# Three masks built on GpSimd instead of loaded, and the weights of x, B, C and dt in one transfer instead of three

## The chip, the cores and the metric

The kernel runs on all 8 cores of one Trainium2 chip, four on each die. Every core has its own sequence of the batch of eight, holds all weights for itself, and exchanges nothing with the others. The time is the device time in microseconds of the slowest core. Before the change the median of 3 runs is 175.28 us (174.84 to 175.37).

## The reference, cut to what matters

One layer: a Mamba-2 block and a mixture of experts, each between two layer norms, with residuals. Per core it is a sequence of 512 tokens of width 256, in float32.

```python
x = x + _layernorm(attn(_layernorm(x)))          # the block of which the start is changed here
x = x + _layernorm(ffn(_layernorm(x)))           # 16 experts, top 4, and a shared expert

# attn:
zxbcdt = u @ W_in                                # 256 x 1156
z, xBC, dt = jnp.split(zxbcdt, [512, 512 + 640], axis=-1)
dt = jax.nn.softplus(dt + dt_bias)
xBC = jax.nn.silu(causal_dwconv(xBC, conv_w, conv_b))
x, B, C = jnp.split(xBC, [512, 576], axis=-1)
y, _ = ssd(x * dt[..., None], -exp(A_log) * dt, B, C, 32)   # scan with masks of the lower triangle
y = (y + x * D) * silu(z)
return (y * rsqrt(mean(y * y) + eps) * norm_w) @ W_out
```

W_in has 1156 columns: 0 to 511 for z, 512 to 1023 for x, 1024 to 1151 for B and C, 1152 to 1155 for dt.

## The kernel before, in words

The program is written out by hand for each engine, with semaphores between them; every engine works through its own list in order.

**Matrix products.** Each float32 operand is split into a high part, rounded to the type fp32r, and a low part, the rest; a product is three matmuls, high by high, low by high and high by low (`three`, L1170 to 1174). So a weight has to be loaded, rounded (win_hi) and subtracted (win_lo) before TensorE can use it.

**The loads at the start.** SyncE issues, in this order: the input x_in in two halves (L326), the four column parts of W_in (L327 to 328), the mask causal (L329), w_o, the router's weights and index. The four parts are, by `W_IN_PARTS` (L28), the columns of B, C and dt (part 0, 132 columns), the first half of x (part 1, 256 columns), the second half (part 2), and z (part 3, 512 columns); each has a semaphore of its own. ScalarE issues `small` and the identity `ident` (L508 to 509), and later the mask `later` (L546). W_in is laid out with row k*128+p in partition p, so each part is 256 rows in memory.

**The first stage.** VectorE takes the statistics of the first half of x_in (`in_stats`), ScalarE the root; x_norm is then transposed on TensorE with `ident` (`turn_input(0)`, L1177, L1181) into a PSUM bank, and ScalarE copies it out as xt_hi (`high_x`, L537). Until then TensorE works off matmuls whose result nobody uses (`keep_warm`, L1186). Meanwhile GpSimd waits for part 0 and makes its win_hi (`high_win_first`, L393) and its win_lo (`split_win(0)`, L401), then the two small copies for dt (L409, L410). TensorE then goes through a fixed order (L1226 to 1243):

```python
pe.wait_ge(sem("win_hi_first"), 1)
pe.wait_ge(sem("xt_hi_done"), 1)
project_bc(0, win_hi, xt_hi, True, False)
turn_input(1)
pe.wait_ge(sem("win_lo_done"), 1)
project_bc(0, win_lo, xt_hi, False, False)
```

after which the rest of B, C and dt follows for both halves of the tokens, then the four heads of x (`project`, from L1273), which need win_lo of parts 1 and 2, and then z. win_hi of parts 1 to 3 is made by ScalarE (`high_win`, L516 to 519): part 1 ahead of the second `high_x`, part 2 behind it, part 3 after two results of the convolution. GpSimd follows with their win_lo. When all four are done, SyncE begins to load the experts' weights into the same space.

**The masks.** `ident` is also used for all later transposes. `causal` is read by GpSimd in `masks` (L425) and by VectorE at L843; `later` is copied by GpSimd to `later_r` in fp32r (L413) and is the weight of `log_decay` on TensorE (L1258).

**GpSimd before the first wait.** It sets constants and zeroes c_act, comb_hi, comb_lo and first_expert (L373 to 388). Nothing of that is needed in the first stage but the constants.

Of the kernel before, what the change touches and what calls it, by code (L numbers as in the profile page):

```python
# [9 lines left out]
D_INNER = HEADS * HEAD_DIM  # L10
# [4 lines left out]
P = 128  # L15
# [9 lines left out]
W_IN_COLS = 2 * D_INNER + 2 * STATE + HEADS  # L25
DT_COL = W_IN_COLS - HEADS

W_IN_PARTS = [slice(2 * D_INNER, W_IN_COLS), slice(D_INNER, 3 * D_INNER // 2), slice(3 * D_INNER // 2, 2 * D_INNER), slice(0, D_INNER)]  # L28
X_PARTS, Z_PART = (1, 2), 3
WARM_UP, MORE, AT_ROOT, FILL = 8, 2, 1, 3  # L30


# [44 lines left out]
def raw_parts(c):  # L77

    every = slice(0, P)
    if c != SHARED_CHUNKS - 1:  # L80
        return [(every, every, w_cols(c))]
    filled, down_cols = slice(P - LAST_ROWS, P), slice(D_OFF, D_OFF + D_MODEL)
    return [(rows, filled, down_cols) for rows in (slice(0, P - LAST_ROWS), filled)] + [(every, every, slice(G_OFF, U_OFF))]
# [35 lines left out]
def sandwich_kernel(nc, x, w_in, w_out, small_d, gates_w, moe_w, ident_d, causal_d, later_d, index_d, out):  # L119
    F32, F32R, U32 = mybir.dt.float32, mybir.dt.float32r, mybir.dt.uint32  # L120
    ALU, ACT, AX = mybir.AluOpType, mybir.ActivationFunctionType, mybir.AxisListType
# [4 lines left out]
    def sem(name):  # L126
        if name not in sems:
            sems[name] = whole.enter_context(nc.semaphore(name))
        return sems[name]
# [5 lines left out]
    def f32(ap):  # L135
        return ap.bitcast(F32)

    def alloc(name, shape, dt=F32):
        return whole.enter_context(nc.sbuf_tensor(name, shape, dt))

    def by_head(ap):
        return ap.rearrange("p (h l) -> p h l", h=HEADS)

    def over(ap, n):

        return ap.unsqueeze(2).to_broadcast([ap.shape[0], ap.shape[1], n])

    def tokens(q):
        return slice(q * P, (q + 1) * P)

    def heads_of(q):
        return slice(q * HEADS, (q + 1) * HEADS)
# [4 lines left out]
    def steps_of(i):  # L157
        return slice(i * PAIR, (i + 1) * PAIR)
# [5 lines left out]
    with whole:  # L164
# [2 lines left out]

        ident = alloc("ident", [P, P])
        causal = alloc("causal", [P, P])
        later = alloc("later", [P, P])  # L170
        later_r = alloc("later_r", [P, P], F32R)
        ones = alloc("ones", [P, 1])
        rows_r = [alloc(f"rows_r{i}", [P, P], F32R) for i in range(2)]
# [35 lines left out]
        seg_hi = alloc("seg_hi", [P, QS, SEQ], F32R)  # L209
# [90 lines left out]
        def expert_rows(r):  # L300

            first = r * P // I_MOE
            cut = min((first + 1) * I_MOE - r * P, P)
            parts = [(slice(0, cut), first)]
            return parts + ([(slice(cut, P), first + 1)] if cut < P else [])
# [7 lines left out]
        def low_done(c):  # L313

            if c == DVE_LOW:
                return sem("w_lo_done_dve"), 1
            return sem("w_lo_done"), c + (c < DVE_LOW)

        with nc.Block() as block:
            @block.sync  # L320
            def _(sp):
                w_in_v = w_in.rearrange("(k p) n -> p k n", p=P)
                x_v = x.rearrange("(q p) d -> p q d", p=P)

                for i in range(2):
                    sp.dma_start(x_in[:, steps_of(i), :], x_v[:, steps_of(i), :]).then_inc(sem(f"x_loaded{i}"), 16)  # L326
                for i, cols in enumerate(W_IN_PARTS):  # L327
                    sp.dma_start(win_raw[:, :, cols], w_in_v[:, :, cols]).then_inc(sem(f"win_loaded{i}"), 16)
                sp.dma_start(causal[:], causal_d).then_inc(sem("causal_loaded"), 16)  # L329
                sp.dma_start(w_o[:], w_out.rearrange("(h p) n -> p h n", p=P)).then_inc(sem("wo_loaded"), 16)  # L330
                sp.dma_start(rw_raw[:], gates_w.rearrange("(k p) e -> p k e", p=P)).then_inc(sem("rw_loaded"), 16)
                sp.dma_start(index[:], index_d).then_inc(sem("index_loaded"), 16)

                def load_raw(c):

                    if c >= RAW_SLOTS:
                        sp.wait_ge(*low_done(c - RAW_SLOTS))
                    for dst_rows, src_rows, cols in raw_parts(c):
                        sp.dma_start(raw[c % RAW_SLOTS][dst_rows, cols], moe_w[c, src_rows, cols]).then_inc(sem(f"raw_loaded{c % RAW_SLOTS}"), 16)


                sp.wait_ge(sem("win_lo_done"), len(W_IN_PARTS))
                for c in range(RAW_SLOTS):
                    load_raw(c)

                for c in range(RAW_SLOTS, W_SLOTS + RAW_SLOTS):
                    load_raw(c)
                sp.wait_ge(sem("comb_t_done"), 1)
                sp.dma_start(comb_dram, comb_t[:]).then_inc(sem("comb_stored"), 16)
                load_raw(W_SLOTS + RAW_SLOTS)  # L350
                sp.wait_ge(sem("comb_stored"), 16)

                def load_spread(r):
                    if r >= SPREAD_SLOTS:

                        sp.wait_ge(sem("weighted_done"), r - SPREAD_SLOTS + 1)
                    for rows, e in expert_rows(r):
                        sp.dma_start(spread[r % SPREAD_SLOTS][rows, :], comb_dram[e:e + 1, :].to_broadcast(
                            [rows.stop - rows.start, SEQ])).then_inc(sem(f"spread_loaded{r % SPREAD_SLOTS}"), 16)

                for r in range(1, ROUTED_CHUNKS):
                    load_spread(r)
                    if W_SLOTS + RAW_SLOTS + r < CHUNKS:
                        load_raw(W_SLOTS + RAW_SLOTS + r)
                for q in range(QS):
                    sp.wait_ge(sem("final_done"), q + 1)
                    sp.dma_start(out[tokens(q), :], final[:, q, :]).then_inc(sem("out_stored"), 16)
                sp.wait_ge(sem("out_stored"), 16 * QS)

            @block.gpsimd  # L370
            def _(pool):
# [8 lines left out]
                    last = nc.gpsimd.memset(f32(rows_r[i][:, i * STATE:(i + 1) * STATE]), 1.0)  # L380
                last.then_inc(sem("constants_set"), 1)
                pool.wait_ge(sem("constants_set"), 1)
                nc.gpsimd.memset(c_act[:], 0.0)
                nc.gpsimd.memset(f32(comb_hi[:]), 0.0)
                nc.gpsimd.memset(f32(comb_lo[:]), 0.0)
# [23 lines left out]
                        nc.gpsimd.tensor_copy(wdt_both[:, :, 0:HEADS], win_hi[:, :, DT_COL:])  # L409
                        nc.gpsimd.tensor_copy(wdt_both[:, :, HEADS:], win_lo[:, :, DT_COL:]).then_inc(sem("wdt_done"), 1)  # L410

                pool.wait_ge(sem("later_loaded"), 16)
                nc.gpsimd.tensor_copy(later_r[:], later[:]).then_inc(sem("later_r_done"), 1)  # L413
                pool.wait_ge(sem("rw_loaded"), 16)
                nc.gpsimd.tensor_copy(rw_hi, rw_raw[:]).then_inc(sem("rw_hi_done"), 1)

                def masks(q):

                    if q == 0:
                        pool.wait_ge(sem("a_lo_done"), 1)  # L420
                        pool.wait_ge(sem("causal_loaded"), 16)

                        pool.wait_ge(sem("warm"), 4)
                    for dst, part in ((seg_hi, a_hi), (seg_lo, a_lo)):
                        last = nc.gpsimd.tensor_tensor(by_head(dst[:, q, :]), causal[:].unsqueeze(1).to_broadcast([P, HEADS, P]), over(f32(part[:, heads_of(q)]), P), ALU.mult)  # L425
                    last.then_inc(sem("seg_built"), 1)
# [50 lines left out]
                for q in range(1, QS):  # L477
                    masks(q)
# [27 lines left out]
            @block.scalar  # L506
            def _(act):
                act.dma_start(small[:], small_d).then_inc(sem("small_loaded"), 16)  # L508
                act.dma_start(ident[:], ident_d).then_inc(sem("ident_loaded"), 16)
                nc.scalar.preload_act_table_set("natural_log_exp_and_others")  # L510
                act.wait_ge(sem("small_loaded"), 16)
                nc.scalar.activation(aneg[:], alog_row, ACT.Exp).then_inc(sem("a_exp_done"), 1)
# [2 lines left out]

                def high_win(i):  # L516
                    cols = W_IN_PARTS[i]
                    act.wait_ge(sem(f"win_loaded{i}"), 16)
                    nc.scalar.activation(win_hi[:, :, cols], win_raw[:, :, cols], ACT.Copy).then_inc(sem("win_hi_done"), 1)

                act.wait_ge(sem("rows_zero"), 1)
# [13 lines left out]
                def high_x(i):  # L535
                    act.wait_ge(sem("xt_filled"), i + 1)
                    nc.scalar.activation(xt_hi[:, :, half_of(i)], p_xt_norm[i][:].rearrange("p (k n) -> p k n", k=KD), ACT.Copy).then_inc(sem("xt_hi_done"), 1)  # L537
# [5 lines left out]
                scale_x_odd(1)  # L543
                high_win(1)
                high_x(1)
                act.dma_start(later[:], later_d).then_inc(sem("later_loaded"), 16)  # L546
                high_win(2)

                def conv_start(o, m):
# [218 lines left out]
            def _(dve):  # L768
# [69 lines left out]
                for o, back in ((2, 1), (3, 1), (2, 2), (3, 2), (4, 1), (2, 3), (4, 2), (3, 3), (4, 3)):  # L838
                    older_tap(o, o - 1, back)

                dve.wait_ge(sem("causal_loaded"), 16)
                dve.wait_ge(sem("cb_filled"), 1)
                nc.vector.tensor_tensor(cb[:], p_cb[:].rearrange("p (q l) -> p q l", q=QS), causal[:].unsqueeze(1).to_broadcast([P, QS, P]), ALU.mult).then_inc(sem("cb_done"), 1)  # L843

# [324 lines left out]
            def _(pe):  # L1169
# [14 lines left out]
                def keep_warm(n):  # L1184
                    for i in range(n):
                        last = nc.tensor.matmul(bank[7][:], seg_hi[:, 0, 0:P], seg_hi[:, 0, :], start=True, stop=True)  # L1186
                    last.then_inc(sem("warm"), 1)
# [4 lines left out]
                keep_warm(MORE)  # L1192
                pe.wait_ge(sem("rs0_done"), 1)
                keep_warm(AT_ROOT)
                pe.wait_ge(sem("ident_loaded"), 16)
                turn_input(0)
                keep_warm(FILL)

# [442 lines left out]
```

## Time and profile before

| | |
|---|---|
| median of 3 runs | 175.28 us (174.84 to 175.37) |
| the profiled execution's own time | 175.11 us |
| span of its slowest core, core 2 | 173.3 us |
| spans of all cores | 171.8 to 173.3 us |
| TensorE matmul busy in core 2 | 166.5 us, 96% of the span |
| VectorE, ScalarE, GpSimd busy | 61%, 55%, 49% |
| mean granted TensorE clock, by core | 0.992 to 1.000 |
| loaded from HBM | 18.86 MB |

The span is the time from the first to the last instruction of a core. The profiled execution's time is 1.8 us longer than the span; that lies around it. All times inside the profile are counted from the start of the span. The landing of a transfer is its issue plus the time that the profile gives to landing.

### The profile page before, as it was taken

What the parts mean: (1) busy time and instruction counts of PE and PEld (TensorE: products, weight loads), DVE (VectorE), ACT (ScalarE), POOL (GpSimd) and SP (SyncE); (2) the same over time, 40 slices, a digit from 0 to 9 for tenths busy, and PEclk for the clock granted to TensorE, in tenths of its full rate; (3) what the DMA queues carried; (4) which work ended last, traced back from release to release, by engine and by line L of the source; (5) the groups of instructions that cost most, each with busy time, mean ns of one, the idle gap of its engine ahead of it and who ended that gap; (6) DMA issues with size and microseconds to landing.
All of it is one profiled execution on the core that took longest, in us unless ns stands there. A gap on an engine that the chain in (4) does not pass through costs nothing.

```text
span 173.3 us, 2931 instructions; the slowest of 8 cores (171.8 to 173.3 us)
## 1 busy us (share of the span) xinstructions
PE 166.5 (96%) x1032; PEld 146.6 (85%) x1032; DVE 106.1 (61%) x239; ACT 94.6 (55%) x177; POOL 85.1 (49%) x82
## 2 busy tenths in 40 slices
PE   6999999999999999999999999999999999999990
PEld 5587877998999999988888888888888888889980
DVE  1738996966747579465776644444444555546584
ACT  3368999978833552684446444444444444443341
POOL 7353999996925400375464444444444444440022
PEclk9999999999999999999999999999999999999997
DMA  3980250002332310065856888965645678220003
GB/s 108 192 265 6 68 208 0 2 2 89 98 81 75 116 65 0 4 154 139 284 169 152 193 157 148 222 156 175 172 156 143 158 148 143 91 61 4 2 0 121
DMA packets 11215, 19.61 MB, mean 113 GB/s; under 512 B 1840, under 2 KB 4784, under 8 KB 11200
## 3 DMA queue, kind: packets, MB, share of 16 engines
q1 hardware_dynamic: 10768, 19.27, 43.1%
q10 hardware_dynamic: 432, 0.15, 0.4%
q8 instruction: 8, 0.13, 0.4%
q14 instruction: 7, 0.06, 0.2%
HBM read 18.86 MB, written 0.56 MB: 112 GB/s over the span
## 4 chain that ended last, share of the span: by engine, by line
PE 89%; DVE 3%; DMA 2%; POOL 2%; issue 1%; POOLq 0%; ACT 0%; DVEq 0%
PE bank L1172 16%; PE bank L1173 16%; PE bank L1174 16%; PE bank L1509 6%; PE bank L1510 6%; PE bank L1511 6%; PE bank L1374 4%; DMA x_in<-in_x 2%; PE bank L1334 2%; PE bank L1186 2%; PE bank L1319 2%; PE bank L1312 1%; POOL win_lo L450 1%; PE bank L1357 1%; PE bank L1181 1%
## 5 line engine op out<-in xcount | busy, mean ns | idle before, releaser
L450 POOL TENSOR_TENSOR w_lo<-win_raw,w_hi 128x768 fp32r<-128x768 f32 x15 | 27.7, 1849 | 34.8 <-ACT w_hi L620 33.5
L713 ACT ACTIVATE seg_hi<-bank 128x512 fp32r<-128x512 f32 (+2 forms) x36 | 18.1, 503 | 48.1 <-DVE bank L1078 48.1
L450 POOL TENSOR_TENSOR win_lo<-win_raw,win_hi 128x768 fp32r<-128x768 f32 (+1 forms) x12 | 21.6, 1801 | 23.3 <-ACT win_hi L620 22.6
L1091 DVE TENSOR_TENSOR seg_lo<-bank,seg_hi 128x512 fp32r<-128x512 f32 (+1 forms) x34 | 19.8, 581 | 17.2 <-ACT seg_hi L713 16.9
L1075 DVE TENSOR_TENSOR weighted<-bank,spread 128x512 f32<-128x512 f32 (+1 forms) x24 | 15.5, 647 | 22.0 <-ACT bank L703 21.3
L1172 PE MATMUL bank<-xt_hi,win_hi 128*128 128x512 f32 (+1 forms) x78 | 27.9, 358 | 0.1
L1173 PE MATMUL bank<-xt_lo,win_hi 128*128 128x512 f32 (+1 forms) x78 | 27.5, 353 | 0.0
L1174 PE MATMUL bank<-xt_hi,win_lo 128*128 128x512 f32 (+1 forms) x78 | 27.5, 353 | 0.0
L1172 PE MATMUL bank<-xt_hi,w_hi 128*128 128x512 f32 (+1 forms) x72 | 25.7, 357 | 0.0
L1173 PE MATMUL bank<-xt_lo,w_hi 128*128 128x512 f32 (+1 forms) x72 | 25.2, 350 | 0.0
L1174 PE MATMUL bank<-xt_hi,w_lo 128*128 128x512 f32 (+1 forms) x72 | 25.2, 350 | 0.0
L1078 DVE TENSOR_TENSOR bank<-weighted,bank 128x512 f32<-128x512 f32 (+2 forms) x36 | 20.8, 577 | 5.9 <-ACT weighted L701 3.4
L703 ACT ACTIVATE bank<-bank 128x512 f32<-128x512 f32 (+1 forms) x24 | 13.1, 548 | 11.9 <-PE bank L1174 11.9
L1509 PE MATMUL bank<-w_hi,seg_hi 128*128 128x256 f32 x60 | 16.8, 280 | 0.0
L1511 PE MATMUL bank<-w_hi,seg_lo 128*128 128x256 f32 x60 | 16.8, 279 | 0.0
L1510 PE MATMUL bank<-w_lo,seg_hi 128*128 128x256 f32 x60 | 16.7, 278 | 0.0
L1174 PEld LDWEIGHTS bank<-xt_hi,win_lo 128*128 128x128 f32 x78 | 14.7, 188 | 2.2
L1172 PEld LDWEIGHTS bank<-xt_hi,win_hi 128*128 128x128 f32 x78 | 14.6, 188 | 2.2 <-DVE seg_lo L1091 0.3
L1173 PEld LDWEIGHTS bank<-xt_lo,win_hi 128*128 128x128 f32 x78 | 14.7, 188 | 1.7
L1174 PEld LDWEIGHTS bank<-xt_hi,w_lo 128*128 128x128 f32 x72 | 13.6, 188 | 1.8
L1172 PEld LDWEIGHTS bank<-xt_hi,w_hi 128*128 128x128 f32 x72 | 13.6, 189 | 1.6
L1173 PEld LDWEIGHTS bank<-xt_lo,w_hi 128*128 128x128 f32 x72 | 13.6, 189 | 1.5
(226 smaller groups left out, 358.3 us busy)
## 6 DMA issues: line engine op xcount, KB each, us to landing
win_raw<-in_moe SPq DMA_DIRECT2D x27, 384.0 KB, 4.0
spread<-comb_scratch SPq DMA_DIRECT2D x7, 256.0 KB, 4.7
spread<-comb_scratch SPq DMA_DIRECT2D x4, 224.0 KB, 4.5
spread<-comb_scratch SPq DMA_DIRECT2D x4, 192.0 KB, 4.9
spread<-comb_scratch SPq DMA_DIRECT2D x4, 160.0 KB, 3.6
x_in<-in_x SPq DMA_DIRECT2D x2, 256.0 KB, 4.3
win_raw<-in_W_in SPq DMA_DIRECT2D x2, 256.0 KB, 6.9
win_raw<-in_W_in SPq DMA_DIRECT2D x1, 512.0 KB, 8.8
```

The lines of the kernel that those rows point to most:

```text
L450: nc.gpsimd.tensor_tensor(w_lo[slot_of(c)][:, w_cols(c)], raw[c % RAW_SLOTS][:, w_cols(c)], f32(w_hi[slot_of(c)][:, w_cols(c)]), ALU.subtr ...
L703: nc.scalar.activation(p_g[b][:, cols], p_g[b][:, cols], ACT.Silu).then_inc(sem("silu_g_done"), 1)
L713: nc.scalar.activation(h_hi[h_slot(s)][rows, cols], hidden_bank(s)[rows, cols], ACT.Copy).then_inc(sem("h_hi_done"), 1)
L1075: nc.vector.tensor_tensor(weighted[b][:, cols], p_g[b][:, cols], spread[r % SPREAD_SLOTS][:, cols], ALU.mult).then_inc(sem("weighted_done" ...
L1078: nc.vector.tensor_tensor(hidden_bank(s)[rows, cols], weighted[b][rows, cols], hidden_bank(s)[rows, cols], ALU.mult).then_inc(sem("hidden_ ...
L1091: nc.vector.tensor_tensor(dst, hidden_bank(s)[rows, cols], f32(h_hi[h_slot(s)][rows, cols]), ALU.subtract).then_inc(sem("h_lo_done"), 1)
L1172: nc.tensor.matmul(dst, lh, rh, start=start, stop=False)
L1173: nc.tensor.matmul(dst, lh, rl, start=False, stop=False)
L1174: return nc.tensor.matmul(dst, ll, rh, start=False, stop=stop)
L1509: nc.tensor.matmul(dst, hh[:, tokens(q)], hi, start=(s == (0, EARLY)[q // PAIR] and q % PAIR == 0), stop=False, skip_group_check=True)
L1510: nc.tensor.matmul(dst, hh[:, tokens(q)], lo, start=False, stop=False, skip_group_check=True)
L1511: last = nc.tensor.matmul(dst, hl[:, tokens(q)], hi, start=False, stop=(s in (EARLY - 1, FIRST_ROUTED - 1, LAST_HALVES[q // PAIR][1])), sk ...
```

## The change

The three mask transfers go (`ident`, `causal`, `later`), and with them the tile `later` and the copy at L413. GpSimd makes the three masks with affine_select from a tile of ones, after the constants and ahead of the four memsets. The tile of ones is the first 128 columns of seg_hi, which VectorE sets at the start (`first_set`) for the matmuls of `keep_warm`. Columns 512 to 1155 of W_in, parts 0, 1 and 2, come in one transfer: 644 columns, so 2576 bytes of each of the 256 rows. Parts 0 to 2 now wait for that one semaphore; the work on them, high_win_first, split_win and high_win, stays cut in the same parts.

```diff
+W_IN_LOADS, LOAD_OF = [slice(D_INNER, W_IN_COLS), slice(0, D_INNER)], (0, 0, 0, 1)
...
-                for i, cols in enumerate(W_IN_PARTS):
+                for i, cols in enumerate(W_IN_LOADS):
                     sp.dma_start(win_raw[:, :, cols], w_in_v[:, :, cols]).then_inc(sem(f"win_loaded{i}"), 16)
-                sp.dma_start(causal[:], causal_d).then_inc(sem("causal_loaded"), 16)
...
                 pool.wait_ge(sem("constants_set"), 1)
+                pool.wait_ge(sem("first_set"), 1)
+                all_ones = f32(seg_hi[:, 0, 0:P])
+                nc.gpsimd.affine_select(ident[:], all_ones, [[-1, P]], ALU.is_equal, 0.0, base=0, channel_multiplier=1).then_inc(sem("ident_set"), 1)
+                nc.gpsimd.affine_select(causal[:], all_ones, [[1, P]], ALU.is_ge, 0.0, base=0, channel_multiplier=-1).then_inc(sem("causal_set"), 1)
+                nc.gpsimd.affine_select(later_r[:], all_ones, [[-1, P]], ALU.is_ge, 0.0, base=-1, channel_multiplier=1).then_inc(sem("later_r_done"), 1)
                 nc.gpsimd.memset(c_act[:], 0.0)
...
-                pool.wait_ge(sem("later_loaded"), 16)
-                nc.gpsimd.tensor_copy(later_r[:], later[:]).then_inc(sem("later_r_done"), 1)
...
-                        pool.wait_ge(sem("causal_loaded"), 16)
+                        pool.wait_ge(sem("causal_set"), 1)
...
-                act.dma_start(ident[:], ident_d).then_inc(sem("ident_loaded"), 16)
...
-                    act.wait_ge(sem(f"win_loaded{i}"), 16)
+                    act.wait_ge(sem(f"win_loaded{LOAD_OF[i]}"), 16)
...
-                act.dma_start(later[:], later_d).then_inc(sem("later_loaded"), 16)
...
-                pe.wait_ge(sem("ident_loaded"), 16)
+                pe.wait_ge(sem("ident_set"), 1)
```

## Rows read from the trace of the kernel before

**Rows 1.** Spans and mean granted clock of cores 0, 1, 2, 6.

```profile
core 0: 172.0 us, clock 0.996
core 1: 173.0 us, clock 0.995
core 2: 173.3 us, clock 0.993
...
core 6: 173.1 us, clock 0.997
```

**Rows 2.** Timeline, cores 0, 1, 2: start us, us, line, idle before and releaser.

```profile
11.36 0.78 ACT L552 ACTIVATE conv<-bank,small 128x512 f32<-128x512 f32 x1 [0.55 <-PE bank L1218]
...
12.38 0.78 ACT L552 ACTIVATE conv<-bank,small 128x512 f32<-128x512 f32 x1 [0.72 <-PE bank L1218]
...
12.77 0.78 ACT L552 ACTIVATE conv<-bank,small 128x512 f32<-128x512 f32 x1 [0.80 <-PE bank L1218]
```

**Rows 3.** Chain that ended last, core 2, 0 to 14 us: start, length.

```profile
0.73 4.05 DMA x_in<-in_x
...
9.56 0.43 PE bank L1218 x2
...
10.81 0.47 PE bank L1218 x4
```

**Rows 4.** Issues of core 2's first stage: KB each, us from issue to landing.

```profile
x_in<-in_x SPq DMA_DIRECT2D x1, 256.0 KB, 4.6
...
ident<-in_ident ACTq DMA_DIRECT2D x1, 64.0 KB, 3.9
...
win_raw<-in_W_in SPq DMA_DIRECT2D x1, 132.0 KB, 5.4
...
win_raw<-in_W_in SPq DMA_DIRECT2D x1, 256.0 KB, 7.5
...
win_raw<-in_W_in SPq DMA_DIRECT2D x1, 512.0 KB, 8.8
...
w_o<-in_W_out SPq DMA_DIRECT2D x1, 512.0 KB, 9.4
```

**Rows 5.** Timeline of core 2's SyncE queue: start and length of the four issues.

```profile
1.74 2.00 SPq L328 DMA_DIRECT2D win_raw<-in_W_in  x4
```

**Rows 6.** Timeline of core 2's GpSimd, to 12 us.

```profile
1.56 0.95 POOL L383 MEMSET c_act<- 128x1024 f32 x1
...
3.64 0.19 POOL L388 MEMSET first_expert<- 1x128 f32 x1
...
7.20 0.40 POOL L393 CAST win_hi<-win_raw 128x264 fp32r<-128x264 f32 x1 [3.36 <-DMA win_raw<-in_W_in]
...
8.62 0.19 POOL L410 CAST wdt_both<-win_lo 128x8 fp32r<-128x8 f32 x1
10.48 1.29 POOL L401 TENSOR_TENSOR win_lo<-win_raw,win_hi 128x512 fp32r<-128x512 f32 x1 [1.67 <-ACT win_hi L519]
```

**Rows 7.** Timelines, GpSimd and TensorE, of cores 0, 1, 6 in turn.

```profile
7.21 0.41 POOL L393 CAST win_hi<-win_raw 128x264 fp32r<-128x264 f32 x1 [3.37 <-DMA win_raw<-in_W_in]
...
8.75 0.66 PE L1181 MATMUL bank<-ident,x_norm 128*128 128x128 f32 x4 [0.30 <-DVE x_norm L794]
...
7.95 0.40 POOL L393 CAST win_hi<-win_raw 128x264 fp32r<-128x264 f32 x1 [4.12 <-DMA win_raw<-in_W_in]
...
9.71 0.71 PE L1181 MATMUL bank<-ident,x_norm 128*128 128x128 f32 x4 [0.69 <-DVE x_norm L794]
...
7.51 0.40 POOL L393 CAST win_hi<-win_raw 128x264 fp32r<-128x264 f32 x1 [3.67 <-DMA win_raw<-in_W_in]
...
9.26 0.72 PE L1181 MATMUL bank<-ident,x_norm 128*128 128x128 f32 x4 [0.79 <-DVE x_norm L794]
```

**Rows 8.** DMA of core 2, 20.5 to 24.3 us: the experts' first weights.

```profile
DMA packets 428, 1.18 MB, mean 311 GB/s; under 512 B 48, under 2 KB 48, under 8 KB 427
```

**Rows 9.** Timeline of core 2: GpSimd's copy of the mask later.

```profile
18.56 0.30 POOL L413 CAST later_r<-later 128x128 fp32r<-128x128 f32 x1
```

More of the change, by code:

```diff
@@ L169, in sandwich_kernel @@
         causal = alloc("causal", [P, P])
-        later = alloc("later", [P, P])
         later_r = alloc("later_r", [P, P], F32R)
@@ L839, in _ @@
                     older_tap(o, o - 1, back)
-                dve.wait_ge(sem("causal_loaded"), 16)
+                dve.wait_ge(sem("causal_set"), 1)
                 dve.wait_ge(sem("cb_filled"), 1)
```

## The prediction

> **What bounds the kernel now.** I read the spans of the cores first. They differ by 1.5 us, between 171.8 and 173.3 [rows 1]. Then, in the timeline of each core, I look for the point after which all of them run alike. It is the end of the projection of B and C, when ScalarE starts the first convolution (L552): at 11.36 us in core 0, 12.38 in core 1, 12.77 in core 2 [rows 2]. Taken from the spans this leaves 160.6 us in each of the three. So from there on the kernel is one stretch of the same length, with TensorE busy 96% of the span, and what decides which core is slowest, and what this change can touch, is the first 11 to 13 us. A delay at L552 appears in full at the end.
>
> The chain of waits of core 2 tells what fills that stage. It begins with x_in, 4.05 us to the landing at 4.78; statistics, root and transposes follow, until TensorE comes to the first matmuls of B and C (L1218) at 9.56 [rows 3]. No piece of the chain is a weight: part 0 of W_in was there at 7.1 and GpSimd had its high part ready at 7.60 [rows 6]. In core 6 alone GpSimd's high part, 7.51 + 0.40, came after the transposed x, and little. The granted clock matters in this stage too. In core 2 two matmuls of 256 columns take 0.43 us at 9.56, and four take 0.47 at 10.81 [rows 3]: the first is the 1.2 GHz level, the second the 2.4 GHz level, and TensorE had been on keep_warm matmuls and transposes in between. In core 0 the four transposes at this place take 0.66 [rows 7], so its clock rose earlier; that is part of why core 2 is the slowest.
>
> After these matmuls TensorE goes on with turn_input(1), and that waits for x_norm: TensorE was idle 0.30 us in core 0, 0.69 in core 1, 0.79 in core 6 [rows 7], and not at all in core 2. That idle time is the slack which a late weight may use up first.
>
> **The masks.** The three affine_selects stand at about 1.5 us, ahead of c_act's memset [rows 6]. I see no such row. Bounds: a memset or cast of 128x128 is the floor, about 0.2 to 0.30 [rows 9]; the ceiling is the two-input operation over 128x512, 1.29 us [rows 6], for a quarter of the elements. I take a quarter of that, 0.32, since select reads and writes each element once. So three take 1.0 us, between 0.6 and 3.9. ident is needed at 7.0 us and is there at 1.9, at worst 2.9. The memsets, which ended at 3.8, end at 4.8, at worst 7.7. What covers them is GpSimd's idle time of 3.36 us before L393 [rows 6], and it becomes longer if the weights land later. Cost 0; if the ceiling held, 0.5 us for a landing as before, nothing for a landing after 7.7. The wait for first_set costs nothing: that memset of VectorE is one of the first instructions, and its end lies before GpSimd's 1.5. The copy of later goes: 0.30 us of GpSimd at 18.56 [rows 9], in front of masks(0), which waits for VectorE's a_lo anyway. Gain 0. The issue of later on ScalarE's queue lay beside a running activation: 0 again. causal is in place 15 us before its first reader.
>
> The three mask transfers are 64 KB each. causal and later landed behind or beside nothing that the first stage waits for: 0. ident was issued on ScalarE's queue between the two halves of x_in and landed at about 5.1, between their landings [rows 3, 4]. It is a ninth of the 576 KB that x_in and ident are together. Half 0 of x_in landed after a stream of 2 us, so up to 0.2 us could come back there; the floor is nothing, because x_in's transfers differ between cores by more than that. I take 0.1 and set it against the rounding of the rest.
>
> **The weights.** Here is the cost. Landings in core 2: x_in's second half at 1.2 + 4.6 = 5.8; the four parts were issued 0.5 us apart from 1.74 [rows 5], so part 0 landed at 7.1, part 2 at 2.75 + 7.5 = 10.2, part 3 at 3.28 + 8.8 = 12.1, w_o at 4.29 + 9.4 = 13.7 [rows 4]. One transfer with parts 0 to 2 has one semaphore, so GpSimd's cast of part 0 waits for 659 KB (644 columns x 4 x 256 rows) and not for 135 KB.
>
> When does it land? The ceiling is 10.2 minus a little for the ident packets, 10.0: the same bytes, as slowly as now. The floor goes by the expert weights, rows of 3 KB, which came at 311 GB/s [rows 8]: 659 KB take 2.1 us, from 5.8 to 7.9. The nearest row to a transfer of long pieces of W_in is part 3: 256 rows of 2048 bytes, and it landed 1.9 us after part 2, where part 2 with the same number of rows at half the length took about 1.7 after part 1. So a row costs nearly the same whatever its length, and the merged transfer has 256 rows where there were 768. I take: the first bytes of each row as now, that is part 0's landing, then the remaining 2048 bytes of each row at part 3's pace, 1.9 us, and 0.2 off for the rows and the ident packets saved. That is part 0's landing + 1.7, 8.8 us in core 2.
>
> From the landing to the first matmul of B and C go 0.06 + 0.40 (the cast) + 0.05 us, and the two matmuls and the entry of turn_input(1) take 0.43 more. So turn_input(1) can start at the landing + 0.95, which is the start of L393 + 2.6, against its start now [rows 6, 7]:
>
> - core 0: 7.21 + 2.6 = 9.8 against 8.75: 1.05 late. Span 172.0 becomes 173.0.
> - core 1: 7.95 + 2.6 = 10.55 against 9.71: 0.85 late. 173.0 becomes 173.85.
> - core 2: 7.20 + 2.6 = 9.8, and it started behind the two matmuls anyway, at 9.56 + 0.43 = 9.99 [rows 3]: 0 late. 173.3 stays.
> - core 6: 7.51 + 2.6 = 10.1 against 9.26: 0.85 late. 173.1 becomes 173.95.
>
> Read the same way the four other cores lose 0.7 to 1.1 us and end between 172.8 and 173.4. Less the 0.1 us of ident's place, the slowest core's span goes from 173.3 to 173.9: **+0.6 us**. It is that little because the core which was last, core 2, is the one with cover. The shift doesn't grow on the way: win_lo of part 0 and the dt copies end 1.6 us after the cast begins [rows 6], ahead of their turn on TensorE; win_lo of part 1 then ends at the landing + 3.0 (1.29 us for it [rows 6]), and the first head of x is reached on TensorE at the landing + 3.5 (0.95, and 2.55 from turn_input(1) to L552 as in core 0: 8.75 to 11.36 [rows 2, 7]). That margin, 0.5 us, is the next thing to be late. win_hi of part 1 on ScalarE stands ahead of the second high_x, but it starts at the landing and takes 0.62, while the transposes that high_x needs end 1.6 after the landing. The expert weights are issued later by the same shift, and they have 5 us of other work on TensorE before them.
>
> The Trainium skill, "DMA: Bandwidth & Descriptors", section "Why a DMA increments its semaphore by 16 and not by 1", says that up to 16 DMA engines work on one transfer, finish independently, and are counted by the semaphore. By this rule the merged transfer is as late as its slowest engine, which speaks for the ceiling of 10.0 rather than the floor, and against this change at all.
>
> **The rivals.**
>
> *B, the long wait.* The three parts land together when part 2 did. In core 0 turn_input(1) would start at 10.0 + 0.95 = 10.95 against 8.75, 2.2 us late, in core 2 1.1 late. The slowest core comes to 174.4 to 175.5 by its own landing: +1.1 to +3, I say +2, 177.3 us. For it: the parts' bytes are the same, and every part of W_in came slower than w_o. Against it: 1.7 us for part 2 and 1.9 for part 3 with twice the bytes.
>
> *C, the weights stream at full pace.* At 311 GB/s from 5.8 us they land at 7.9; TensorE's slack in cores 0, 1 and 6 and the cast hide nearly all of it, the slowest core loses nothing: 175.2. For it: w_o, 512 rows of 1 KB, landed 1.6 us after part 3, and the expert weights. Against it: part 0, 135 KB, needed 1.3 us after x_in. The Trainium skill, "DMA: Bandwidth & Descriptors", section "Bandwidth", has 341 GB/s for 1 MB and 138 for 64 KB and advises large transfers; by its larger figure the 659 KB are an estimated 1.9 us, a landing at 7.7.
>
> *D, the other side: x_in comes sooner.* ident's rows on the second queue lie in the stretch of x_in. If they, and not the bytes, make half 0 land at 4.78 in core 2 and so put its L552 1.4 us behind core 0's [rows 2], then the slow cores gain up to 0.9, the part that the clock doesn't explain, at the head of the chain; after a loss of 0.2 for the weights this is -0.7 us, 174.6. It decides from the point where the x chain gains more than the slack is overdrawn. Against it: all cores had the same ident transfer, and most were not late.
>
> *E, the clock.* In a core like core 2 TensorE has an empty stretch before its first B and C matmuls while it is still at 1.2 GHz. If the rise is put off by 3 us, each us of matmuls in it costs half a us more: +1.5 on top, 177.3. For it: core 2 rose only between 9.56 and 10.81 us [rows 3]. Against it: the gap there is nearly 0 for a landing at 8.8.
>
> That the change doesn't do what it says isn't a case: the DMA and the wait are plain.
>
> **How the numbers follow.** The profiled execution took 175.11 us, 173.3 of span and 1.8 around it; the median of the runs is 0.17 above. So forecast A is 175.28 + 0.6 = 175.9. Chances: A 0.41, B 0.17, C 0.22, D 0.12, E 0.08. 0.3% is 0.5 us, about what a measurement can tell from no change; A lies just beyond it at 175.8 and counts three fifths as slower, two fifths as same. Slower: 0.25 + 0.17 + 0.08 and 0.02 of C, 0.52. Same: 0.16 of A and 0.19 of C, 0.35. Faster: D and 0.01 of C, 0.13. The range leaves out most of D and the upper part of B and E: 174.9 to 177.5. A alone would be 175.5 to 176.4.
>
> **What will show it.** L393 should start at about 8.8 us in a core like core 2, and 1.5 to 1.8 later than now in every core; its releaser stays the DMA. TensorE should have an idle time before L1218 whose releaser is POOL's win_hi at L393, in most cores. L552 should start at 12.3 to 13.1 in the slowest cores, and span less L552 should still be 160.6. The affine_selects should be three rows of some 0.3 us at 1.6 to 2.6. A landing before 8 shows C, after 9.7 B, x_in in before 4 in all cores D. Wrong altogether it would be if the 160.6 us behind L552 changed, or if GpSimd reached the cast later than the landing.

## The result

The changed kernel takes 178.07 us (median of 7 runs, 177.79 to 179.4) against 175.28. The ratio of the two sets of executions is 1.0176, 95% interval 1.0152 to 1.0200: slower by 1.8% (the two medians alone would give 1.6%). The prediction was 175.9 us with a range up to 177.5, so it had the sign and not the size: 2.8 us were lost where 0.6 were forecast. Executions in which cores of a die ran at a clock of 0.9 or less, which happens to every kernel here and adds some 20 us, are left out of all times, spans and medians below.

Every core is slower, and all of them have a lower mean clock. These are the spans and clocks of the changed kernel's cores, the counterpart of [rows 1]:

```profile
core 0: 175.9 us, clock 0.990
core 1: 175.9 us, clock 0.988
core 2: 175.5 us, clock 0.986
core 3: 175.2 us, clock 0.990
core 4: 175.9 us, clock 0.990
core 5: 175.9 us, clock 0.986
core 6: 175.6 us, clock 0.989
core 7: 177.7 us, clock 0.987
```

The profiled execution took 179.4 us and is the slowest of the seven. Core 7 ends late for a reason of its own: its last three stores take 3.2 us from issue to landing (median), where the last two of core 2 need 1.8. So the readings below go by core 0 and core 2 where they can.

The timeline of core 0 answers to [rows 2, 6, 7] (start, length, idle time before and what ended it):

```profile
1.65 0.29 POOL L384 TENSOR_SCALAR_AFFINE_SELECT ident<-seg_hi 128x128 f32<-128x128 f32 x1
1.91 0.29 POOL L385 TENSOR_SCALAR_AFFINE_SELECT causal<-seg_hi 128x128 f32<-128x128 f32 x1
2.15 0.29 POOL L386 TENSOR_SCALAR_AFFINE_SELECT later_r<-seg_hi 128x128 fp32r<-128x128 f32 x1
...
7.05 0.60 ACT L538 ACTIVATE xt_hi<-bank 128x512 fp32r<-128x512 f32 x1 [0.72 <-PE bank L1181]
...
9.77 0.40 POOL L397 CAST win_hi<-win_raw 128x264 fp32r<-128x264 f32 x1 [5.09 <-DMA win_raw<-in_W_in]
10.22 0.51 PE L1218 MATMUL bank<-xt_hi,win_hi 128*128 128x256 f32 x2 [2.51 <-POOL win_hi L397]
...
10.57 0.60 PE L1181 MATMUL bank<-ident,x_norm 128*128 128x128 f32 x4
...
14.30 0.78 ACT L552 ACTIVATE conv<-bank,small 128x512 f32<-128x512 f32 x1 [1.98 <-PE bank L1218]
```

The transposed x was ready at 7.65, and TensorE had nothing to do for 2.51 us until GpSimd's cast of the weights of B and C, which itself began at 9.77, when the merged transfer was there. turn_input(1) starts at 10.57 instead of 8.75 [rows 7], 1.8 us late. But L552 starts at 14.30 instead of 11.36 [rows 2], 2.9 us late. The stretch between these two, 2.61 us before, takes 3.73 now, with the same instructions in it. The windows of TensorE in core 0 say why (stretch and its length, busy time and matmuls, granted clock, DMA share, GB/s):

```profile
8.00:10.20 2.20, 0.00 (x0) 1.00 0.92 296
10.20:11.20 1.00, 0.98 (x7) 1.00 0.89 265
11.40:13.60 2.20, 2.20 (x14) 0.59 0.24 62
13.80:15.00 1.20, 1.20 (x7) 0.50 0.00 0
15.40:16.50 1.10, 1.10 (x8) 1.00 0.00 0
```

From 8.0 to 10.2 TensorE is empty, and some 1.5 us after it has begun to work again its clock stands at half, 1.2 GHz instead of 2.4. At 15.4 it is whole again. In the profile of before, such windows give 1.00 in every core from 0 to 20 us.

The chain of waits of core 7, against [rows 3], names the new head of the path: the weights, no more x_in.

```profile
1.80 8.83 DMA win_raw<-in_W_in
10.63 0.05 issue
10.69 0.41 POOL win_hi L397
11.10 0.04 issue
11.14 0.50 PE bank L1218 x2
11.65 0.44 PE bank L1181 x4
12.08 0.63 PE bank L1218 x4
12.71 0.85 PE bank L1223 x4
13.56 0.85 PE bank L1218 x4
```

One can see the clock in it: four matmuls of L1218 take 0.63 us at 12.08 and 0.85 at 13.56; in [rows 3] four of them took 0.47.

The loads of core 0 and then of core 2, against [rows 4] (size, us from issue at 1.8 to landing):

```profile
win_raw<-in_W_in SPq DMA_DIRECT2D x1, 644.0 KB, 7.9
...
win_raw<-in_W_in SPq DMA_DIRECT2D x1, 644.0 KB, 8.4
```

That is 9.7 and 10.2 us. L397 gives the landing of each core: between 9.3 and 10.6 over the eight. It is about the time at which part 2 alone used to land: 10.2 in core 2 [rows 4, 5], and 10.6 on average over the eight cores, where the merged transfer lands at 10.0. 768 pieces made into 256 bought little: 0.6 us, and the merged transfer is issued 1 us before part 2 was.

The seven executions together show what the fallen clock does to the slowest core. 30 of their 56 cores have a mean clock of 0.990 or less, and the slowest core of each of the seven is one of these. The mean clock is a rough sign of a fall in this stage, since it also contains one in the last microseconds, where TensorE has little left to do: in core 2 of before the clock is 1.00 up to 168 us and 0.87 from 168 to 172. 0.990 is a line that I drew. In two later sets of executions of the kernel before, 4 of 360 cores lie at it or below. Median span by clock, over all cores:

| kernel | cores | clock over 0.990 | 0.990 or less |
|---|---|---|---|
| before, run beside the first four experiments | 128 | 172.7 us | no core |
| changed | 56 | 173.9 us (26) | 175.7 us (30) |

So a core whose clock stays whole loses 1.2 us, and one whose clock falls 3.0. The 1.8 us between the two are not the clock alone. A later landing makes a longer gap, so the cores that fall are also those with the later weights, as the second experiment shows. With eight cores, some core nearly always has both.

The price of the clock by itself can be read from the profile. From the start of turn_input(1) to L552 the eight cores need 3.63 to 4.22 us. Three cores of the second experiment, with the same order of work and a whole clock, need 2.65 to 2.74. Behind L552 the cores whose clock is still low there (0, 3, 4 and 7) lose another 0.2 to 0.4. That makes 1.0 to 1.6 us for a core whose clock falls.

### The profile page after: what moved, and what is told of

Same layout as the page of the kernel before. It is cut to its first block, busy times and chain, and to the rows that moved or that the text cites. A ratio compares the mean times of both kernels' runs of the same rounds, so it can differ in the third digit from the quotient of the medians.

```text
span 177.7 us, 2930 instructions; the slowest of 8 cores (175.2 to 177.7 us)
## 1 busy us (share of the span) xinstructions
PE 166.5 (94%) x1032; PEld 146.4 (82%) x1032; DVE 106.2 (60%) x239; ACT 94.6 (53%) x177; POOL 85.6 (48%) x84
## 4 chain that ended last, share of the span: by engine, by line
PE 85%; DMA 5%; POOL 2%; DVE 2%; issue 2%; SPq 1%; POOLq 0%; ACT 0%; DVEq 0%
PE bank L1172 16%; PE bank L1174 15%; PE bank L1173 15%; PE bank L1509 6%; PE bank L1510 6%; PE bank L1511 6%; DMA win_raw<-in_W_in 5%; PE bank L1374 4%; PE bank L1334 2%; PE bank L1319 1%; PE bank L1218 1%; PE bank L1312 1%; POOL win_lo L452 1%; PE bank L1357 1%; PE bank L1223 1%
```

## The experiments

**The masks alone.** W_in in its four parts, everything else as changed.

```diff
-W_IN_LOADS, LOAD_OF = [slice(D_INNER, W_IN_COLS), slice(0, D_INNER)], (0, 0, 0, 1)
+W_IN_LOADS, LOAD_OF = W_IN_PARTS, (0, 1, 2, 3)
```

> The changed kernel with W_in loaded in its four column parts again; the masks stay on GpSimd and their three transfers stay away. Theory 1 (the whole loss comes from the later weights): the time is that of the kernel before, 175.3 us, ratio 0.998 to 1.002; L1218 starts when the transposed x is there. Rival (the three selects, 0.29 us each, or the memsets behind them cost something in the first stage): over 176 us, and TensorE idle before L1218 on GpSimd's win_hi in most cores.

175.20 us, ratio 1.0008 (0.9986 to 1.0031). No difference: the masks are free. Its cores again (two of eight):

```profile
core 2: 173.5 us, clock 0.993
core 3: 171.9 us, clock 0.993
```

The cast in core 3 starts at 6.99. TensorE's weight load waits 0.48 us for it, while its matmuls hardly pause, and core 3 is the fastest of all. Such small waits are paid by slack.

**The merged transfer alone.** The kernel before, masks loaded, parts 0 to 2 in one transfer.

```diff
+W_IN_LOADS, LOAD_OF = [slice(D_INNER, W_IN_COLS), slice(0, D_INNER)], (0, 0, 0, 1)
-                for i, cols in enumerate(W_IN_PARTS):
+                for i, cols in enumerate(W_IN_LOADS):
-                    act.wait_ge(sem(f"win_loaded{i}"), 16)
+                    act.wait_ge(sem(f"win_loaded{LOAD_OF[i]}"), 16)
```

> The kernel before with parts 0 to 2 of W_in in one transfer; the masks are loaded as before. Theory 1: all of the loss is here, 178.1 us, ratio 1.016, or up to 0.3 us more because the ident packets lie in the same stretch. Rival (half of the loss belongs to the masks): 176.5 us or less.

178.20 us, ratio 1.0173 (1.0138 to 1.0207): the whole loss. This profile has cores of both kinds side by side. First core 0, whose clock stayed whole, then core 5, whose clock fell (weights' cast, first B and C matmuls, L553, which is L552 of before):

```profile
9.37 0.40 POOL L394 CAST win_hi<-win_raw 128x264 fp32r<-128x264 f32 x1 [5.54 <-DMA win_raw<-in_W_in]
9.83 0.50 PE L1219 MATMUL bank<-xt_hi,win_hi 128*128 128x256 f32 x2 [2.03 <-POOL win_hi L394]
...
12.82 0.78 ACT L553 ACTIVATE conv<-bank,small 128x512 f32<-128x512 f32 x1 [0.89 <-PE bank L1219]
...
10.50 0.40 POOL L394 CAST win_hi<-win_raw 128x264 fp32r<-128x264 f32 x1 [6.67 <-DMA win_raw<-in_W_in]
10.96 0.50 PE L1219 MATMUL bank<-xt_hi,win_hi 128*128 128x256 f32 x2 [3.47 <-POOL win_hi L394]
...
15.28 0.78 ACT L553 ACTIVATE conv<-bank,small 128x512 f32<-128x512 f32 x1 [2.23 <-PE bank L1219]
```

From L1219 to L553 core 0 needs 2.99 us, core 5 4.32. The clock makes 1.33 us in this stretch alone. The spans are 173.5 and 176.4 us; of the other 1.6 us between them 1.1 is the later landing. It is so in the whole profile: the three cores whose clock stayed whole (0, 2 and 7) began the cast at 9.3 to 9.4, the five whose clock fell at 10.1 to 10.5.

**The gap filled.** Nine more keep_warm matmuls in the place where TensorE was empty; weights about as late as in the changed kernel.

```diff
-WARM_UP, MORE, AT_ROOT, FILL = 8, 2, 1, 3
+WARM_UP, MORE, AT_ROOT, FILL = 8, 2, 1, 12
```

> The changed kernel with 12 instead of 3 keep_warm matmuls between the first transposes and the wait for the high part of B and C: 9 more, about 2.1 us at the high clock, which end before the weights are there. Theory 1a (of the loss of 2.8 us, 3.4 us of TensorE at the low level make about 1.5 to 1.7 us, which the idle time before L1218 brings about, and the later landing makes the rest): the clock no longer falls, mean clock 0.996 and more in every core, 176.4 us. Rival 1b (the landing alone makes the loss; the low clock lies beside other waits): 178 us with the clock whole. A core whose clock is still low at 8 us would finish the nine late, by up to 1.5 us.

177.04 us, ratio 1.0128 (1.0096 to 1.0160): 1.0 us of the 2.8 came back. In the profiled execution no core's clock falls in this stage; core 0 works through:

```profile
7.42 3.02 PE L1186 MATMUL bank<-seg_hi 128*128 128x512 f32 x12
10.28 0.40 PE L1218 MATMUL bank<-xt_hi,win_hi 128*128 128x256 f32 x2
```

L1218 to L552 (13.07) is 2.79 us there, against 4.08 in the changed kernel's core 0. In 6 of the 48 cores of its six executions the mean clock was still 0.990 or less, with a median span of 175.3, while the others' was 174.3. So the fill removes most falls, which shows that the idle time brings them about. It gave back 1.0 us and not the 1.5 to 1.7 that I expected, and the falls that remain are at most a part of the reason: in all three executions that took over 177.5 us a core with a whole clock is the slowest (0.998, 0.997 and 0.997), in one of them level with a core of 0.989. What made those cores late is not shown, as none of the three was profiled. One candidate is the fill itself: in core 0 above, the cast was done at 9.85 and TensorE came to L1218 at 10.28, behind the fill. Another is the last stores: in the profile the time from VectorE's last result to the end of the span is 2.3 us in core 0 and 3.0 in core 1.

This run also gives the sizes. With nearly all clocks whole the median core has a span of 174.3 us, against 172.7 before and 175.1 for all cores of the changed kernel. So in the median core the late weights, with what the fill itself may cost, make 1.6 us and the clock 0.8. In the median of the slowest cores it is 2.3 (173.0 to 175.3) and 1.0 (to 176.3).

**z held back.** Everything behind the merged transfer is issued only when that has landed.

```diff
                 for i, cols in enumerate(W_IN_LOADS):
+                    if i:
+                        sp.wait_ge(sem("win_loaded0"), 16)
```

> The changed kernel, but SyncE waits for the merged transfer before it issues z's part and all loads behind it. Theory 2a (the merged transfer lands at 10 us because engines which are ahead already read z and w_o and take the bandwidth): it lands at 8.7 to 9.2 us, and the time falls by 1 us or more unless z, then landing at about 13, is late for its turn (its high part starts at 16). Rival 2b (its own bytes and the memory's answers to them set the landing): it lands at 10 as in the changed kernel and the time stays at 178 us.

Only two executions count, with 176.47 and 176.74 us, and there is no ratio. The landings are clear. The cast begins at 8.5 to 9.6 us in the eight cores, 8.9 on average. In the three profiles without the hold that average is 9.8 to 10.1, in the later one with it 8.8. Cores 3 and 6:

```profile
8.55 0.40 POOL L399 CAST win_hi<-win_raw 128x264 fp32r<-128x264 f32 x1 [3.88 <-DMA win_raw<-in_W_in]
9.01 0.50 PE L1220 MATMUL bank<-xt_hi,win_hi 128*128 128x256 f32 x2 [1.49 <-POOL win_hi L399]
...
9.12 0.40 POOL L399 CAST win_hi<-win_raw 128x264 fp32r<-128x264 f32 x1 [4.46 <-DMA win_raw<-in_W_in]
9.58 0.51 PE L1220 MATMUL bank<-xt_hi,win_hi 128*128 128x256 f32 x2 [1.82 <-POOL win_hi L399]
```

Core 3 kept its clock (1.000, span 172.6); core 6 did not (0.988, 174.5). So it was the traffic behind it, z and w_o and what follows them, that put the merged transfer's landing off by 0.9 to 1.3 us. Whether these loads take the engines' time or the memory's, these runs don't tell. z itself was not late for its turn: from the first convolution (L552 in the changed kernel) to VectorE's last result all eight cores need 158.3 to 158.4 us, as before.

**The same again**, for more runs.

> The changed kernel with z and all behind it issued after the merged transfer has landed, once more, since holding gave two undisturbed runs. If the competition of z and w_o is worth 1.2 to 1.5 us through landing and clock together: 176.4 to 176.9 us, ratio 1.008 to 1.011, and fewer cores with a mean clock of 0.990 or less than the 30 of 56 of the changed kernel. If the two were lucky: 177.5 and more.

None of its executions counts, so it decides nothing between its two expectations. What there is are the 16 cores of the two executions above: a median span of 173.35 us against 175.1 for the changed kernel's 56, and 2 of 16 with a clock of 0.990 or less. The direction is plain; how much of the slowest core's time holding saves rests on two executions, and on the next experiment.

**Held back and filled.**

```diff
+                    if i:
+                        sp.wait_ge(sem("win_loaded0"), 16)
-WARM_UP, MORE, AT_ROOT, FILL = 8, 2, 1, 3
+WARM_UP, MORE, AT_ROOT, FILL = 8, 2, 1, 8
```

> The changed kernel with z and all behind it issued after the merged transfer has landed (as in the run before), and 8 instead of 3 keep_warm matmuls: 5 more, 1.2 us at the high clock. If the loss of the changed kernel is made of three terms, weights read in competition with z and w_o (1.2 us), a fallen clock, and the bytes themselves: 175.8 us, slower than before by 0.5 us and more, landing at 8.5 to 9.5, no core below a mean clock of 0.990. If filling does nothing beyond holding: 176.6 us, as the two undisturbed runs of holding alone.

176.21 us, ratio 1.0081 (1.0048 to 1.0114), landings at 8.4 to 9.0 in the profile; 175.8 was expected. Of 1.76% loss 0.81 is left with both cures. In the main this must be the part of the bytes themselves: 659 KB landed at 8.4 at the earliest, 135 KB had landed at 6.9 to 7.9. That is argued and not measured apart, and 3 of the 56 cores still had a clock of 0.990 or less, one of them the slowest core of the slowest execution (177.78 us).

**x of its own, B, C and dt of their own.** The two halves of x stay merged, part 0 is loaded alone ahead of them.

```diff
-W_IN_LOADS, LOAD_OF = [slice(D_INNER, W_IN_COLS), slice(0, D_INNER)], (0, 0, 0, 1)
+W_IN_LOADS, LOAD_OF = [slice(2 * D_INNER, W_IN_COLS), slice(D_INNER, 2 * D_INNER), slice(0, D_INNER)], (0, 1, 1, 2)
```

> The changed kernel, but B, C and dt come in a transfer of their own again, and only the two halves of x are merged (three transfers of W_in: 132, 512 and 512 columns). Theory 3a (merging as such is harmless, the loss comes from what TensorE's first matmuls wait for): the time of the kernel before, 174.8 to 175.3 us, no idle time before L1218 over 0.6 us, no fallen clock. Rival 3b (any merged transfer is late for its reader): ScalarE's high part of x's first half, now started at 10 instead of 8.6 to 9.8 us, holds up the second high_x, which stands behind it; then over 175.8 us.

175.46 us, ratio 1.0013 (0.9996 to 1.0031), and no core of 88 with a clock of 0.990 or less. Merging as such is not the fault; the loss hangs on what stands first in TensorE's list. The rival was seen too, in small. ScalarE in core 1 waits for the merged x, and the second xt_hi behind it starts 2.4 us after its x_norm is scaled:

```profile
7.80 0.51 ACT L534 ACTIVATE x_norm<-x_norm,rs 128x256 f32<-128x256 f32 x1
10.12 0.63 ACT L520 ACTIVATE win_hi<-win_raw 128x512 fp32r<-128x512 f32 x1 [1.81 <-DMA win_raw<-in_W_in]
10.66 0.58 ACT L538 ACTIVATE xt_hi<-bank 128x512 fp32r<-128x512 f32 x1
```

The median core has 173.3 us, where before has 172.6 beside it, so merging these two costs 0.7 us there. The slowest cores' median goes only from 173.4 to 173.7. Why they hardly notice was not looked into.

**Parts as before, z held back.** Masks on GpSimd, W_in in its four parts.

```diff
+                    if i == Z_PART:
+                        sp.wait_ge(sem("win_loaded2"), 16)
```

> Masks on GpSimd, W_in in its four parts, z and all behind it issued after part 2 has landed. If transfers behind it slow the parts as they slowed the merged one, part 2 lands at 8.7 to 9.5 instead of 10.2 us, but nothing waits for it in most cores: the time of masks alone, 174.8 to 175.2 us; only a core like core 6 of the profile of before, where part 2 landed at 11.8, gains. If z, then landing at 12.5 to 15, is late for its turn: over 175.8.

175.35 us, ratio 1.0006 (0.9986 to 1.0027): no difference from before, a little above the 174.8 to 175.2 that I expected. Here z did come late in some cores. In core 4, the slowest of the profile with 174.0 us, TensorE waits 1.50 us at 19.36 for z's low part, so part of the time hides what the earlier landings gained. Its parts 1 and 2 in core 0, with the same in the kernel with masks alone below (mean of the two landings after issues 0.5 us apart):

```profile
win_raw<-in_W_in SPq DMA_DIRECT2D x2, 256.0 KB, 5.9
...
win_raw<-in_W_in SPq DMA_DIRECT2D x2, 256.0 KB, 6.8
```

So traffic behind them costs the parts 0.9 us in core 0, though they stand ahead of it in the same queue; over the eight cores the means are 5.9 and 7.1, a difference of 1.2. And it settles the question of rows against bytes, without that traffic: part 2, the last of the three, lands at 8.6 to 8.9, 8.8 on average, when z is held back behind it. The merged transfer, with the same bytes in a third of the pieces, then lands at 8.4 to 9.5, 8.8 on average too.

**x_in ahead of the parts.** Masks on GpSimd, W_in in its four parts. SyncE waits for the second half of x_in before it issues part 1 and all behind it.

```diff
+                    if i == 1:
+                        sp.wait_ge(sem("x_loaded1"), 16)
```

> Masks on GpSimd, W_in in its four parts, but SyncE waits for the second half of x_in before it issues part 1 of W_in and all behind it. Theory 4a (x_in's second half, landing at 4.8 to 7.5 us, is held up by engines that are ahead in W_in): it lands at 4.6 to 5.5 in all cores, part 0 at 6.5, and the slow cores gain; part 1 lands at about 8.6, in time: 174.3 us, 0.5 faster than before. Rival 4b: parts 1 and 2 land later than their readers, 9 and 10.5 us, and TensorE waits for win_lo of x: 175.5 us and more.

175.78 us, ratio 1.0051 (1.0020 to 1.0082): slower. In core 1 TensorE waits 2.15 us for the second xt_hi, which stands on ScalarE behind the high part of part 1:

```profile
8.82 0.66 PE L1183 MATMUL bank<-ident,x_norm 128*128 128x128 f32 x4 [0.31 <-DVE x_norm L796]
12.56 0.50 PE L1220 MATMUL bank<-xt_hi,win_hi 128*128 128x256 f32 x2 [2.15 <-ACT xt_hi L540]
```

Core 0, whose x_in came early, ended at 171.4 us, core 1 at 174.5. x_in itself gained little: its two halves take 3.7 us to landing on average over the cores, and 3.8 with the masks alone. Rival 4b holds, though the wait is for xt_hi and not for win_lo.

**A longer warm-up.** Masks on GpSimd, four parts.

```diff
-WARM_UP, MORE, AT_ROOT, FILL = 8, 2, 1, 3
+WARM_UP, MORE, AT_ROOT, FILL = 10, 2, 1, 3
```

> Masks on GpSimd, W_in in four parts, and 10 instead of 8 keep_warm matmuls at the start, so that TensorE has no gap at about 5 us while it waits for the statistics. Theory 5a (a gap there puts off the rise of the clock in some cores, as in core 2 of the profile of before, and such a core is the slowest): 174.7 to 175.0 us, no core rises after 8 us. Rival 5b (two more matmuls at the low level, 0.94 us, stand in front of the transposes where x_in is early): 175.3 to 175.8 us.

174.99 us, ratio 0.9997 (0.9978 to 1.0016): no difference from before, so the gain that theory 5a hoped for does not show. No version that I ran is faster than the kernel before.

## Why the prediction was wrong, step by step

- *The last 160.6 us are one stretch, a delay at L552 appears in full at the end.* Right in the main, with two exceptions. Core 2 has 175.5 - 14.98 = 160.5, the eight cores have 160.5 to 162.4. The work from L552 to VectorE's last result is 158.4 us before and after, and 158.6 to 158.8 in the four cores whose clock was still low behind L552. The stores behind it vary: from that last result to the end it is 2.2 to 2.7 us before, and 2.2 to 3.8 in the changed kernel, with core 7 at 3.8. So the slowest core of the profile owes over 1 us to its stores, which the prediction took as fixed.
- *The masks cost nothing.* Right, term by term: three selects of 0.29 us (0.32 was taken), the memsets ended at 4.7 us, and the kernel with the masks alone is at 1.0008.
- *The landing at 8.8 us in core 2.* This term failed first. I took part 0's landing plus part 3's pace, and concluded that a row costs the same whatever its length. The cast started at 10.29 in core 2 and at 9.4 to 10.7 in all. Parts 2 and 3 had been measured while the transfers behind them were already being read, so the gap between two landings was no price of the rows. The hold experiments give both halves: 8.4 to 9.5 without traffic behind, 9.3 to 10.6 with it. That the landings without it include my 8.8 is luck, since I had taken no such traffic away. My ceiling, part 2's old landing, was the right value, and the nearest row in size and place. The rule that the prediction cites from the Trainium skill, "DMA: Bandwidth & Descriptors", section "Why a DMA increments its semaphore by 16 and not by 1", is that a transfer's DMA engines finish independently and are counted by the semaphore. It leaned to the ceiling, and the landing of 10.2 in core 2 agrees with that, but no run here shows the engines one by one.
- *The clock.* This is the step that was missing. The sum priced the wait of TensorE by its length only. I had the low clock as rival E, but only for a core that hadn't risen yet and with a chance of 0.08. What the chip did was another thing: it took the clock back from cores that had it, in the middle of the projections, after TensorE had been idle for 2.2 to 3.1 us. That costs such a core 1.0 to 1.6 us, about as much as the late weights themselves. The slow matmuls which the prediction read in core 2 of before (two in 0.43 us at 9.56) are as long as at 1.2 GHz, but the profile's clock has 1.00 for that time, so that record does not show such a start. My own landing already meant an idle time of some 1.3 us, and rival B one of 2.5; I should have asked of each what the clock does.
- *Core 2 is last and has cover.* The cover was too small for the real landing: its turn_input(1) starts at 11.34, 1.35 us behind the 9.99 of the prediction, and its L552 is 2.2 us late. And it was one execution's order of cores taken for a rule. In the changed kernel's seven executions the slowest core is 7, 1, 4, 1, 4, 7, 3. A time that is a maximum over eight cores isn't protected by one core's slack; the cores take turns.
- *The rivals.* B had the landing right (10.0) but gave 177.3, since it too left the clock out. C fell with the landing, and so did the 7.7 us estimated beside it: no core landed before 9.3. D fell with the masks alone, which gained no time. x_in itself may have come sooner: its halves take 4.2 and 4.3 us to landing, on average over the cores, in the two kernels that load ident, and 3.7 to 4.0 in the others. So the 0.1 us taken for it may have been too little, but nothing of it reached the end. E is described above.

The sum with the measured terms, for a core whose clock falls: 172.7 us before, 1.0 to 1.6 for the clock, and 1.4 to 2.0 for the late weights, which is what remains to its 175.7. The slowest core's median goes from 173.0 to 176.3, that is 3.3, against 2.8 in the medians of the time. I added these terms up after the fact, and how they share the slowest core's loss is known only from the filled gap: 1.0 us came back, and 1.8 did not.

## What to carry to other kernels

A merged transfer is ready for its first reader when the last byte for its last reader is there. Cut transfers by what the engine at the head of the path waits for, and let merge what has slack: of three merged parts, merging the two behind the first cost 0.1% of the time, within the uncertainty, and taking in the first about 1.6%. And price an idle time of TensorE twice, once for its length and once for the matmuls behind it, which may run at half clock. If a wait cannot be avoided, matmuls with no use in its place get some of it back, here 1.0 of 2.8 us.

## What the runs showed of the hardware

- Transfers which stand behind another in the same queue delay it: with z, w_o and the loads after them held back, the merged 659 KB were cast at 8.8 and 8.9 us on average over the cores, without that at 9.8 to 10.1, though these loads stood behind it in the queue.
- In the range of 528 to 2576 bytes the length of the pieces made little difference to when 659 KB had landed. Without traffic behind them 768 pieces and 256 pieces were both there at 8.8 us on average; with it the 768 were there at 10.5 to 10.6 and the 256 at 9.7 to 10.0.
- The clock fell in the middle of the projections, from 1.00 to 0.50, in all eight cores of the changed kernel's profile after idle times of 2.2 to 3.1 us, and with the gap filled in none.
- The length of a gap alone doesn't decide whether the clock falls. In the kernel with z held back it fell in core 6 after an idle time of 1.82 us and stayed in core 5 after 1.94; in the merged kernel core 0 kept it after 2.03. Which cores it takes differs from execution to execution.
- The last stores, four of 128 KB each, end 2.2 to 3.8 us after VectorE's last result in the changed kernel, while the 158.4 us from L552 to that result are the same in all eight cores of before and of the filled gap.
- An affine_select over 128x128 takes 0.29 us on GpSimd, as much as a cast of the same tile (0.30 us [rows 9]).
